# Bias rows instead of bias columns, and a new order of the set-up of a four-layer conditioned network

**Trace summary.** One profiled execution on the slowest core, in us unless ns is written; L12 is line 12 of the kernel. 1 busy time (PEld: TensorE's weight loads), 2 busy tenths in 40 slices (PEclk: granted clock), 3 DMA queues, 4 the chain that ended last, 5 costly groups with the idle time before them and its releaser, 6 DMA issues.

```text
span 354.6 us, 9353 instructions
## 1 busy us (share of the span) xinstructions
PE 276.4 (78%) x3981; PEld 217.5 (61%) x3981; DVE 234.9 (66%) x356; ACT 199.8 (56%) x278; POOL 144.3 (41%) x133
## 2 busy tenths in 40 slices
PE   4869966477896988698959995989698686877574
PEld 3636854274684876487738784777487566655453
DVE  0234796962599687948796889678968876691120
ACT  2413266614357695758576957684769557673021
POOL 8220314618536182607460656172619351424030
PEclk9868865557999999789999999999999997789898
DMA  6999976977862779477928697779577856003401
GB/s 209 363 218 205 200 187 162 244 141 165 190 155 70 155 212 226 116 150 218 218 60 161 194 234 173 134 218 228 139 163 189 195 132 140 17 2 37 125 4 59
DMA packets 61984, 56.81 MB, mean 160 GB/s; under 512 B 26760, under 2 KB 47160, under 8 KB 61814
## 3 DMA queue, kind: packets, MB, share of 16 engines
q1 hardware_dynamic: 61686, 55.99, 67.0%
q0 software_dynamic: 256, 0.22, 0.2%
HBM read 17.79 MB, written 8.92 MB: 75 GB/s over the span
## 4 chain that ended last, share of the span: by engine, by line
DVE 30%; PE 20%; issue 13%; POOL 11%; SPq 11%; ACT 9%; DMA 5%; POOLq 0%; ACTq 0%; DVEq 0%
ACT z L584 6%; DVE z L743 6%; SPq L289 5%; PE psum L1047 5%; DVE row_max L740 5%; POOL rest L474 5%; POOL z L467 4%; DVE part_l L731 4%; PE psum L1097 4%; PE psum L1001 3%; DVE row_sum L750 3%; DMA o_t<-o_rows 3%; SPq L361 3%; DVE y L787 3%; DVE x L789 3%
## 5 line engine op out<-in xcount | busy, mean ns | idle before, releaser
L595 ACT ACTIVATE diag<-z_t 32x512 f32<-32x512 f32 x128 | 89.3, 697 | 16.7 <-DVE z_t L760 14.0
L467 POOL TENSOR_TENSOR z<-z,row_inv 128x512 f32<-128x512 f32 x32 | 38.3, 1197 | 138.2 <-DVE row_inv L753 138.2
L1017 PE MATMUL psum<-diag,keys_v 128*16 128x128 f32 x1024 | 38.8, 301 | 36.7 <-ACT diag L595 27.8
L1001 PEld LDWEIGHTS psum<-gram 98*32 98x32 bf16 x2048 | 58.3, 221 | 12.9 <-issue 7.1
L1001 PE MATMUL psum<-gram 98*32 98x32 bf16 x2048 | 61.3, 308 | 5.6 <-DVE z L743 3.3
L584 ACT ACTIVATE z<-z 128x512 f32<-128x512 f32 x32 | 28.0, 874 | 59.1 <-DVE z L743 58.5
L1017 PEld LDWEIGHTS psum<-diag,keys_v 128*16 128x16 f32 x1024 | 30.0, 114 | 44.9 <-ACT diag L595 37.3
L1047 PE MATMUL psum<-o_t,w_mod 128*128 128x256 f32 x128 | 33.4, 419 | 7.8 <-DMA o_t<-o_rows 6.6
L480 POOL TENSOR_TENSOR w_mod<-w_t,table_c 128x1024 f32<-128x1024 f32 x16 | 36.9, 2327 | 4.7 <-DVE x L789 4.7
L760 DVE STREAM_TRANSPOSE z_t<-z 128x512 f32<-128x512 f32 x32 | 29.5, 922 | 9.7 <-POOL z L467 9.7
L979 PE MATMUL psum<-x_t,w_mod 128*128 128x256 f32 x128 | 35.5, 439 | 0.4 <-DVE w_mod L879 0.4
(11 more groups left out here) (112 smaller groups left out, 356.0 us busy)
## 6 DMA issues: line engine op xcount, KB each, us to landing
gram<-part_h SPq DMA_DIRECT2D x48, 256.0 KB, 5.6
gram<-part_m SPq DMA_DIRECT2D x32, 256.0 KB, 6.8
x_in<-in_x_dram SPq DMA_DIRECT2D x8, 512.0 KB, 9.9
gram<-part_l SPq DMA_DIRECT2D x16, 256.0 KB, 3.6
keys_dram<-keys SPq DMA_DIRECT2D x32, 128.0 KB, 6.3
keys_v<-keys_dram SPq DMA_DIRECT2D x8, 512.0 KB, 4.4
o_t<-o_rows SPq DMA_DIRECT2D x32, 128.0 KB, 4.5
out_dram<-out_sb SPq DMA_DIRECT2D x8, 512.0 KB, 8.9
```

The lines of the kernel that those rows point to most:

```text
L467: pool.tensor_tensor(z[:, b], z[:, b], row_inv[:, b, :].unsqueeze(2).to_broadcast([P, GC, 32]), ALU.mult).then_inc(norm_done, 1)
L595: act.activation(diag[r, b, :, r], z_t[r, b], ACT.Copy).then_inc(diag_done, 1)
L1001: last = mm(psum[32 * q:32 * q + 32, SC + n % 2, 32 * g:32 * g + 32], left[:, :, q * G + grp], right[:, :, q * G + grp], start=True, stop= ...
L1017: last = mm(psum[32 * c:32 * c + D, OB + n % 2, P * r:P * (r + 1)], keys_v[:, s.par, :, c * GC + n * 4 + r], diag[:, n % 2, c * 4 + r, :], ...
```

**Old kernel.**

- median of 3 runs: 355.63 us (355.31 to 359.49)
- profiled execution, its own time: 356.29 us
- its span in the profile: 354.6 us
- mean granted TensorE clock: 0.884 of full speed
- busy: PE, DVE, ACT, POOL: 78%, 66%, 56%, 41% of the span

**Task.**

```python
def modulated_linear(x, s, aff_w, aff_b, w, b):
    style = s @ aff_w.T + aff_b
    w_mod = w[None] * style[:, None, :]
    demod = rsqrt(sum(w_mod * w_mod, axis=2) + 1e-8)
    return einsum('bni,boi->bno', x, w_mod * demod[:, :, None]) + b

# layer 0: the attention is taken over the 16 heads of one row
kx = modulated_linear(x, s, k_aff_w, k_aff_b, k_w, k_b).reshape(B, N, 16, 16)
A = softmax(einsum('bnhd,bnjd->bnhj', kx, kx) / 4)
x = x + modulated_linear(einsum('bnhj,bnjd->bnhd', A, kx).reshape(B, N, F), s, o_aff_w, o_aff_b, o_w, o_b)
# layer 1
x = x + clip(modulated(x, s, weight, affine_w, affine_b) + bias, -256, 256)
# layer 2
w_down = down[None] * (s @ dgamma)[:, None] + (s @ dbeta)[:, None]
w_up = up[None] * (s @ ugamma)[:, None] + (s @ ubeta)[:, None]
x = x + (relu(x @ w_down) @ w_up + x)
# layer 3
U = (s @ W_dec + b_dec).reshape(B, 257, 30)
param = einsum('bik,kj->bij', U, V)
x = x + (x @ param[:, :-1] + param[:, -1:])
```

**Modification.** Six biases were loaded as columns, element by element, by SyncE, in two groups around `W_dec`. Now ScalarE's queue loads them as six rows, TensorE transposes them (once as they are, once permuted by DVE), and DVE copies the columns to `biases`. `W_dec` is the last load of the set-up on SyncE instead of the seventh. Step 0's three parts are split one after the other on DVE; the remainder was computed on GpSimd, and other set-up work of DVE stood between. The decoder runs after the other set-up matmuls and in front of the first scores; step 1's key projection goes behind those scores. `decoder_in` comes before step 1's spread instead of after it. On GpSimd the additions and products on the factors come before step 0's weight modulation, and `inner_matrices` moves from behind step 2's key projection to in front of it. For step 0, DVE's `split_low` comes before the third shift.

```diff
 @block.sync body:
                 if "X" in stages:
                     load_x(following(following(s)))
+                if s.i == 0:
+                    decoder_in()
                 if "P" in stages:
                     spread(following(s))
-                if s.i == 0:
-                    decoder_in()
 @block.sync set-up:
             load(x_in[:, 0], x_rows[0:T, :].rearrange("(q p) f -> p q f", p=P), ld_x[0])
-            load_biases(((0, ka_b, False), (3, k_b, True)), ld_bias_k)
-            load(w_dec_sb, w_dec, ld_wdec)
             for n, w in ((1, oa_w), (2, la_w)):
                 load(raw_a[:, n], w.rearrange("(k p) s -> p k s", p=P), ld_w)
             for n, w in ((1, o_w), (2, w1)):
                 load(raw_w[:, n], w.rearrange("(k p) i -> p k i", p=P), ld_w)
-            load_biases(((4, o_b, False), (1, oa_b, True), (2, la_b, False), (5, b1, False)), ld_bias)
             load_x(Step(1, 1, 0))
 ...
             load(down_sb[:, :, :], down.rearrange("(k p) h -> p k h", p=P), ld_g)
+            load(w_dec_sb, w_dec, ld_wdec)
 @block.gpsimd body:
-                if "B" in stages:
-                    if s.i == 0:
-                        pool.wait_ge(su_tab, 7)
-                    ...
-                    modulate(1, s, 0, wo_done)
-                    ...
-                    modulate(2, s, 8, w1_done)
                 if s.i == 0:
                     pool.wait_ge(ld_u, 64)
 ...
+                if "B" in stages:
+                    if s.i == 0:
+                        pool.wait_ge(su_tab, 7)
+                    ...
+                    modulate(1, s, 0, wo_done)
+                    ...
+                    modulate(2, s, 8, w1_done)
             pool.wait_ge(mask_done, 2)
-            residue(Step(0, 0, 0))
 @block.scalar set-up:
+            for n, v in enumerate((ka_b, oa_b, la_b, k_b, o_b, b1)):
+                act.dma_start(bias_rows[n:n + 1, :], v.rearrange("(o f) -> o f", o=1)).then_inc(ld_bias, 16)
             weights(0)
             x_evacuate(Step(0, 0, 0))
             square_roots(0)
             keys_evacuate(Step(0, 0, 0))
-            x_evacuate(Step(1, 1, 0))
             weights(1)
             weights(2)
+            x_evacuate(Step(1, 1, 0))
 @block.vector body:
                 if "P" in stages:
                     split_middle(a)
+                if s.i == 0:
+                    split_low(a)
 ...
-                if "P" in stages:
+                if "P" in stages and s.i > 0:
                     split_low(a)
 @block.vector set-up:
-            dve.wait_ge(ld_bias_k, 16 * 2)
+            dve.wait_ge(ld_bias, 16 * 6)
+            dve.tensor_copy(bias_perm[:, :].rearrange("p (c d a) -> p c d a", c=KC, d=D), perm(bias_rows[:, :]))                .then_inc(su_bias_p, 1)
+            dve.wait_ge(su_bias_t, 1)
+            columns_t = psum[:, 1, BIAS:BIAS + 24].rearrange("p (o c n) -> p o n c", o=2, c=KC)
+            dve.tensor_copy(biases[:, 0:6:2, :], columns_t[:, 0, 0:6:2, :]).then_inc(su_bias, 1)
+            dve.tensor_copy(biases[:, 5:6, :], columns_t[:, 0, 5:6, :]).then_inc(su_bias, 1)
+            dve.tensor_copy(biases[:, 1:5:2, :], columns_t[:, 1, 1:5:2, :]).then_inc(su_bias, 1)
+            dve.wait_ge(su_bias, 3)
             styles(0, slice(0, 1))
 ...
-            split_high(first)
             dve.wait_ge(ld_w, 16 * 4)
             for o in range(KC):
                 dve.tensor_copy(o_w_perm[:, o].rearrange("p c (d a) -> p c d a", d=D), perm(raw_w[:, 1, o, :]))\
                     .then_inc(su_perm, 1)
-            dve.wait_ge(ld_bias, 16 * 4)
-            keep_x(first)
-            dve.wait_ge(su_u, UCH // 2)
-            dve.tensor_copy(u_sb[:, 0:2, :], psum[:, 6:8, :]).then_inc(su_u_ev, 1)
+            split_high(first)
+            dve.wait_ge(h_done, 1)
+            dve.tensor_tensor(rest[:, :, :], keys[:, :, :], part["h"][:, :, :], ALU.subtract).then_inc(r1_done, 1)
+            split_middle(first)
+            split_low(first)
 ...
-            split_middle(first)
-            split_low(first)
+            keep_x(first)
 ...
             dve.memset(psum[:, OB:OB + 2, :], 0.0).then_inc(su_o0, 1)
+            dve.wait_ge(su_u, UCH // 2)
+            dve.tensor_copy(u_sb[:, 0:2, :], psum[:, 6:8, :]).then_inc(su_u_ev, 1)
 @block.tensor body:
                 if "K" in stages:
                     project_keys(a)
-                if s.i == 1:
-                    inner_matrices()
 ...
                 if "S" in stages:
                     scores(a, 0)
                     scores(a, 1)
+                if s.i == 0:
+                    inner_matrices()
 @block.tensor set-up:
             weight_transposes(0)
+            pe.wait_ge(ld_bias, 16 * 6)
+            pe.wait_ge(su_aff, 2)
+            for c in range(KC):
+                mm(psum[:, 1, BIAS + 6 * c:BIAS + 6 * c + 6], bias_rows[:, c * P:(c + 1) * P], ident[0:6, 0:6],
+                   is_transpose=True, start=True, stop=True)
+            pe.wait_ge(su_bias_p, 1)
+            for c in range(KC):
+                last = mm(psum[:, 1, BIAS + 12 + 6 * c:BIAS + 18 + 6 * c], bias_perm[:, c * P:(c + 1) * P], ident[0:6, 0:6],
+                          is_transpose=True, start=True, stop=True)
+            last.then_inc(su_bias_t, 1)
             x_transposes(first)
-            pe.wait_ge(su_aff, 2)
 ...
             project_keys(first)
-            pe.wait_ge(ld_wdec, 16)
-            pe.wait_ge(su_var, 1)
-            decoder(0)
-            x_transposes(following(first))
             pe.wait_ge(ld_w, 16 * 4)
 ...
             weight_transposes(1)
             weight_transposes(2)
-            pe.wait_ge(su_u_ev, 1)
-            decoder(1)
+            x_transposes(following(first))
 ...
             square_sums((1, 2))
-            project_keys(following(first))
+            pe.wait_ge(ld_wdec, 16)
+            pe.wait_ge(su_var, 1)
+            decoder(0)
+            pe.wait_ge(su_u_ev, 1)
+            decoder(1)
             pe.wait_ge(su_rows_ev, 3)
             pe.wait_ge(su_var, 2)
             scores(first, 0)
             scores(first, 1)
+            project_keys(following(first))
             steps(pe, body)
```

More of the change, by code:

```diff
@@ L109, in cond_resid_kernel @@
         biases = sb("biases", [P, 9, KC])
+        bias_rows = sb("bias_rows", [6, F])
+        bias_perm = sb("bias_perm", [6, F])
         eps_t = sb("eps_t", [P, 96])
@@ L179, in cond_resid_kernel @@
         ld_up = sem("ld_up")
-        ld_bias_k = sem("ld_bias_k")
         ld_bias = sem("ld_bias")
+        su_bias_p = sem("su_bias_p")
+        su_bias_t = sem("su_bias_t")
+        su_bias = sem("su_bias")
         ld_x = [sem(f"ld_x{p}") for p in range(2)]
@@ L263, in cond_resid_kernel @@
         SUM_BANK = (7, 1)
+        BIAS = 448
         DEM = (slice(0, 2 * B), slice(2 * B, 6 * B))
@@ L289, in load @@
                 sp.dma_start(dst, src).then_inc(s, 16)
[L291 to L296, removed]
             def decoder_out():
@@ L511, in body @@
                     normalise(s, 3)
-                if "B" in stages:
-                    if s.i == 0:
-                        pool.wait_ge(su_tab, 7)
-                    wait(pool, x2_done, 2 * s.i)
-                    wait(pool, c1_mm, 2 * s.i)
-                    modulate(1, s, 0, wo_done)
-                    wait(pool, c2_mm, 2 * s.i)
-                    modulate(2, s, 8, w1_done)
                 if s.i == 0:
@@ L534, in body @@
                                            .to_broadcast([P, B, KC, RANK]), ALU.mult).then_inc(su_ug, 1)
+                if "B" in stages:
+                    if s.i == 0:
+                        pool.wait_ge(su_tab, 7)
+                    wait(pool, x2_done, 2 * s.i)
+                    wait(pool, c1_mm, 2 * s.i)
+                    modulate(1, s, 0, wo_done)
+                    wait(pool, c2_mm, 2 * s.i)
+                    modulate(2, s, 8, w1_done)
             pool.wait_ge(mask_done, 2)
-            residue(Step(0, 0, 0))
             pool.wait_ge(su_dem, 2)
@@ L564, in keys_evacuate @@
                 if a.i == 0:
-                    act.wait_ge(ld_bias_k, 16 * 2)
+                    act.wait_ge(su_bias, 3)
                 else:
```

**Effect.** Run time went up by 1.3%.

| | before | after |
|---|---|---|
| median of 6 runs | 357.19 us (353.02 to 360.10) | 359.97 us (357.71 to 361.53) |
| ratio, 95% interval | | 1.0132 [1.0083, 1.0181] |
| profiled execution, its own time | 356.29 us | 360.5 us |
| its span | 354.6 us | 358.7 us |
| mean granted TensorE clock | 0.884 | 0.875 |

Predicted were 351.5 us. Single executions of either kernel scatter by several microseconds; the ratios compare fast executions alone, so they can differ from the quotient of the medians, which is 1.0078 here.

The account below looks back on a forecast made before the run. The prediction took the start to be bound by SyncE's queue of transfer issues and what stands behind it; 4.5 us won at the first scores, 1 us lost, 0.5 us won gave about 4 us: 351.5 us, range 346.5 to 355.5.

Parts of the forecast that it names:

- first scores 3.5 to 5 us earlier: Set-up up to step 0's first scores: with column loads off SyncE's queue, they start 3.5 to 5 us earlier, net.
- the 5.5 us between the high part's readiness and its first issue: Step 0's high part: ready at 18.84 us, transfers issued only from 24.36 us, counted as 5.5 us of slack.
- The decoder and its evacuation: Set-up: both move in front of the first scores, after work DVE and TensorE still have there; no separate time given.
- The cost of the keys: Set-up: keys now wait for six bias rows and two rounds of small transposes, estimated at 1 to 2 us.
- The reload, 1 us: SyncE before step 1's parts: waiting for the decoder's store and issuing the factors' loads loses 1 us.
- The stretch to the output projection, 0.5 us won: Up to step 0's output projection: GpSimd's factor wait disappears, inner product moves ahead of step 2's key projection; about 0.5 us won.
- The sum: Whole kernel: 4.5 us at first scores, 1 us lost to loads, 0.5 us won: about 4 us, carried unchanged.
- The named way to the other side: SyncE at step 1: store wait and factor issues delay its parts by more than the start gains; then about 359 us.

**Why the prediction was wrong.**

The forecast was 351.5 us, about 4 us faster; measured was 359.97 against 357.19 us, ratio 1.0132, and 1.0159 in a second comparison. By plain medians of all executions on record it is 358.7 (12) against 355.1 us (47), 1.0% slower.

The main cause, as far as the runs show it: the change delays the decoder's result, by putting the decoder and its evacuation at the end of a chain of TensorE and DVE work, and at the same time makes SyncE put that result's store and reload in front of step 1's parts. With the step loop put back, the kernel stood at 1.0021 of before; with the set-up put back, at 0.9985; with both changed, at 1.0132 and 1.0159. Step 0's output projection starts at 94.4 and 95.2 us in two traces of the change, at 91.05 before, at 92.13 with the step loop put back and at 92.34 with the set-up put back.

- **The step that failed: first scores 3.5 to 5 us earlier.** The forecast took the 5.5 us between the high part's readiness and its first issue as slack, less 1 to 2 us for the keys. (That makes 3.5 to 4.5 us; the forecast's range went to 5, and its sum used 4.5.) That the queue of issues stops being the limit was right: the last low-part issue ends at 30.7 us instead of 35.05. But the forecast did not follow what then came last. The first scores start at 42.70 us instead of 42.25, and the first shift at 47.68 instead of 44.26. Two things were given no time:
  - *The decoder and its evacuation.* The forecast named them as work in front of the scores and gave them no chain. The scores wait behind the decoder's products, and the shift behind DVE's copies of the decoder's result (43.80 to 47.65 us). Two of these copies took 2.73 and 1.47 us beside the score matmuls, 3.65 us until the next copy began; with the set-up put back they ran ahead of the scores in 0.67 us each, 1.29 us until the next. That is 2.4 of the 3.4 us by which the shift is late; that the score matmuls slow them is likely and was not tested.
  - *The transfers.* With the issues early, the DMA engines are full (DMA share 1.08 from 27 to 39 us), and the last low part lands at 40.3 us instead of 42.0, 10.4 us after its issue instead of 7.6. In the eight traces with the new set-up it lands at 39.6 to 41.5 us, in the three with the old one at 42.0 to 43.6. With the decoder's first half moved ahead into idle time, in an execution whose clock recovered, the scores waited for this landing and started at 41.71 us. So without the decoder some 2 us were there to be won at the landing (1.7 between the two main traces, 2.3 between the means of the eight and the three), and not 3.5 to 5.
- **The clock.** The durations of the page before were taken over. Before, TensorE's slow stretch (granted 0.50 from 21 to 30 us) lay beside the issue queue, off the chain. Now DVE, splitting step 0's three parts one after the other, leaves TensorE idle for 3.5 us, and the products behind it, now on the chain, run at 0.50: 3.60 us instead of 1.96 for the square sums. With small matmuls that keep it busy, the clock stayed at 1.0 up to 33 us, the first shift came 2.5 us earlier than in the second trace of the change (45.44 against 47.97) and the output projection 1.5 us earlier. In kernels cut to four steps this brought 219.64 down to 218.08 us, with 217.82 for the cut kernel before: by medians nearly the whole loss. In the whole kernel it brought nothing that could be measured (1.0175). The two do not agree, so how much of the loss is the clock stays open.
- **The cost of the keys** was estimated at 1 to 2 us for rows and transposes. Step 0's high split starts at 21.38 us instead of 18.15; 1.3 us of that is the key weights landing later in that execution (first transposes at 6.40 instead of 5.12). With the step loop put back they landed about as before (5.24), and it starts at 19.95. The size was right.
- **The reload, 1 us, was mis-sized.** It takes 4.6 us of issues. With the set-up put back, the first issue of step 1's high part comes 5.4 us later and step 1's scores start 5.1 us later. From that issue to those scores it is 18.0 to 18.8 us in all eleven traces. So the reload is paid in full, and the earlier low split, which spares SyncE a wait of 2.4 us, brings nothing there: the low part then lands 6.2 us after its issue instead of 3.9.
- **The stretch to the output projection, 0.5 us won, was mis-sized the other way.** It shrinks from 18.35 to 14.56 us with the set-up put back. The net of the two, 1.3 us lost at the projection, is not far from the 0.5 us forecast, but by luck: two errors of 3 to 4 us cancel.
- **The sum** added the terms as if each moved the end by its own amount. At step 1's scores the halves do add up: 2.4 us for the set-up, 5.1 for the loop, 6.8 for both. At the output projection they do not: 1.1 and 1.3 us alone, 3.4 and 4.1 together. Alone, the set-up's 2.4 us were partly hidden behind the wait for the factors; the changed step loop removes that wait, and with it the cover. The traces agree with this and are too few to show it: the excess of 1.0 to 1.8 us is about what lies between two traces of the same instructions before the change (91.05, and 92.55 in the kernel cut to four steps). The ratios carry it (1.0021 and 0.9985 against 1.0132 and 1.0159); by plain medians the gap is smaller (1.0040 and 0.9998 against 1.0078 and 1.0117).
- The named way to the other side, step 1's parts delayed by more than the start gains, about 359 us, is near in its number and right about the parts. But it had a gain at the start, and there was none: of the 7.3 us by which step 1's parts are late, 3.7 come from late keys.

The later steps are the same instructions, and from the output projection on they took between 259.3 and 264.6 us in the traces of whole kernels. This scatter is as large as the effect and keeps smaller questions from being settled on the whole kernel. That the loss is wholly ahead of the projection holds for the two traces compared; the kernels cut to four steps show 1.8 us (medians) to 3.3 us (ratios) of it.

**What to carry to other kernels.**

When a queue of issues is the chain, taking work off it is worth only the distance to the next chain: follow that one too, with the clock it will get. Here there were two. The transfers themselves filled the DMA engines and landed 1.7 us earlier where their issues ended 4.4 us earlier; and TensorE, which came onto the chain behind idle time, ran there at half of its clock. Where two edits each use the same slack, test them together as well as alone: here neither half cost anything that could be measured and both together did. And a reload that goes to the front of a queue is paid by everything behind it, so its issue time belongs in the sum in full.

**What the runs showed of the hardware.**

In this kernel DVE's scalings of SBUF tiles took several times as long beside GpSimd's work on SBUF. Step 0's scaling of the next key weights took 1.15 us before, when GpSimd had just finished. After the change it lies beside GpSimd's weight modulation. DVE's rows:

```profile
73.38 3.05 DVE L708 TENSOR_SCALAR x_res<-x_t,biases 128x512 f32<-128x512 f32 x2
76.35 7.02 DVE L701 TENSOR_SCALAR w_mod<-w_t,table_a 128x256 f32<-128x256 f32 x4
```

and GpSimd's:

```profile
76.10 6.01 POOL L476 TENSOR_TENSOR w_mod<-w_t,table_c 128x1024 f32<-128x1024 f32 x2
```

It ends at 83.37 us. Here it is off the chain: the key projection that needs it starts at 88.78, behind the inner product. The Trainium skill (GPSIMD Engine Reference, section "Specifications") says that GpSimd shares its SBUF interfaces with VectorE and that there is contention with DVE instructions in a 2-port perf mode or with two SBUF inputs. The trace does not tell the mode; the slowdown fits, with 7.02 us against 1.15.

Issue time on SyncE's queue was not small here. The Trainium skill (DMA: Bandwidth & Descriptors, section "Issuing engines are not separate DMA queues") says that issuing from several engines saves only the issue time, usually small beside the transfer. In this kernel four reload issues took 4.6 us of SyncE, about as long as each of the two large ones took to land (4.2 and 5.2 us).
